# Taking out 124 unread products of TensorE from a layer of experts, attention and experts

**Trace summary.** One profiled execution on the slowest core, in us unless ns is written; L12 is line 12 of the kernel. 1 busy time (PEld: TensorE's weight loads), 2 busy tenths in 40 slices (PEclk: granted clock), 3 DMA queues, 4 the chain that ended last, 5 costly groups with the idle time before them and its releaser, 6 DMA issues.

```text
span 1633.2 us, 36231 instructions
## 1 busy us (share of the span) xinstructions
PE 1376.5 (84%) x11734; PEld 1204.5 (74%) x11734; DVE 1085.7 (66%) x3464; ACT 662.5 (41%) x1422; POOL 796.5 (49%) x984
## 2 busy tenths in 40 slices
PE   2969899999998898989879898889987978899650
PEld 2868888899998566966568565869975658799650
DVE  4577775885455787587875777648558977774433
ACT  2333332555665443334323444225644423356330
POOL 4466466656665420032018400486655435566746
PEclk9979999999999999899989999899999998999785
DMA  3634233657568312331223302335673448666765
GB/s 117 204 113 130 87 97 109 207 168 181 178 189 191 97 53 70 106 113 57 66 72 109 93 21 82 113 97 178 184 184 115 128 152 275 191 159 198 202 196 169
DMA packets 175696, 222.48 MB, mean 136 GB/s; under 512 B 18864, under 2 KB 156208, under 8 KB 175152
## 3 DMA queue, kind: packets, MB, share of 16 engines
q1 hardware_dynamic: 131552, 121.69, 22.9%
q0 software_dynamic: 28416, 77.63, 19.5%
q10 hardware_dynamic: 15568, 20.97, 3.7%
HBM read 123.76 MB, written 96.47 MB: 135 GB/s over the span
## 4 chain that ended last, share of the span: by engine, by line
PE 54%; DVE 22%; POOL 8%; issue 7%; DMA 4%; ACT 3%; SPq 0%; PEldq 0%; ACTq 0%; DVEq 0%; POOLq 0%; PEld 0%
PE bank L1728 10%; PE bank L1729 9%; PE bank L1730 9%; PE bank L1711 7%; PE bank L1793 4%; PE bank L2150 3%; DVE bn_stats L1298 2%; PE bank L1976 2%; DVE score_maxima L1590 2%; POOL expert_gate_up_high L822 2%; DVE score_maxima L1645 2%; POOL rows_and_results L841 2%; PE bank L1770 1%; PE bank L1772 1%; PE bank L2077 1%
## 5 line engine op out<-in xcount | busy, mean ns | idle before, releaser
L841 POOL DMA_INDIRECT rows_and_results<-normalised_by_token,rows_of_slots x336 | 319.5, 951 | 168.3 <-PE bank L1711 104.1
L783 POOL DMA_INDIRECT gathered_results<-slot_results,slot x160 | 153.6, 960 | 300.2 <-DVE combined_rows L1551 203.4
L1728 PE MATMUL bank<-expert_gate_up_high,rows_transposed_high 128*128 x672 | 207.1, 308 | 40.2 <-DVE rows_transposed_low L1483 38.8
L1483 DVE TENSOR_TENSOR rows_transposed_low<-bank,rows_transposed_high 128x512 fp32r<-128x512 f32 x168 | 115.7, 689 | 133.1 <-ACT rows_transposed_high L978 132.9
L1729 PE MATMUL bank<-expert_gate_up_low,rows_transposed_high 128*128 x672 | 191.7, 285 | 0.0
L1730 PE MATMUL bank<-expert_gate_up_high,rows_transposed_low 128*128 x672 | 191.4, 285 | 0.0
L1728 PEld LDWEIGHTS bank<-expert_gate_up_high,rows_transposed_high 128*128 128x128 f32 x672 | 130.1, 194 | 46.0 <-issue 45.2
L1728 PE MATMUL bank<-rows_transposed_high,shared_gate_up_high 128*128 128x256 f32 x512 | 163.1, 319 | 0.8 <-DVE hidden_work L1213 0.8
L856 POOL TENSOR_SCALAR keys_high<-iota,place_in_page_of_choice 128x128 fp32r<-128x128 f32 x74 | 44.5, 601 | 236.5 <-issue 175.0
L1729 PE MATMUL bank<-rows_transposed_low,shared_gate_up_high 128*128 128x256 f32 x512 | 156.3, 305 | 0.0
L1730 PE MATMUL bank<-rows_transposed_high,shared_gate_up_low 128*128 128x256 f32 x512 | 156.0, 305 | 0.0
(11 more groups left out here) (288 smaller groups left out, 4017.9 us busy)
## 6 DMA issues: line engine op xcount, KB each, us to landing
slot_results<-rows_and_results SPq DMA_DIRECT2D x120, 256.0 KB
partial_sums<-rows_and_results SPq DMA_DIRECT2D x96, 256.0 KB, 2.2
rows_and_results<-partial_sums SPq DMA_DIRECT2D x72, 256.0 KB, 4.1
normalised_by_token<-normalised_rows SPq DMA_DIRECT2D x64, 256.0 KB, 3.2
slot_results<-rows_and_results ACTq DMA_DIRECT2D x48, 256.0 KB
rows_and_results<-in_L_attn_hidden_states SPq DMA_DIRECT2D x32, 256.0 KB, 3.5
rows_and_results<-normalised_by_token,rows_of_slots POOLq DMA_INDIRECT x336
expert_down_low<-expert_down_low_parts ACTq DMA_DIRECT2D x2, 2048.0 KB, 9.0
```

The lines of the kernel that those rows point to most:

```text
L783: gp.indirect_dma_start(into[:, t, k, :], None, ys[part], bass.IndirectOffsetOnAxis(ap=slot[:, b, k, 2 * i + t:2 * i + t + 1], axis=0))\
L841: gp.indirect_dma_start(rows[:, i % NS, t, :], None, norm_d[0:(part["batches"][-1] + 1) * S], bass.IndirectOffsetOnAxis(ap=listed[:, page: ...
L1483: dve.tensor_tensor(flat(xt_l[:, k]), bank[k][:], flat(xt_h[:, k]).bitcast(F32), ALU.subtract)\
L1728: pe.matmul(out_, lh, rh, start=first, stop=False)
```

**Old kernel.**

| what | value |
|---|---|
| median of 3 runs (lowest to highest) | 1631.35 us (1630.28 to 1639.32) |
| the profiled execution's own time | 1635.52 us |
| its span | 1633.2 us |
| TensorE busy (PE) | 1376.5 us, 84% |
| VectorE busy (DVE) | 1085.7 us, 66% |
| ScalarE busy (ACT) | 662.5 us, 41% |
| GpSimd busy (POOL) | 796.5 us, 49% |
| chain that ended last, by engine | PE 54%, DVE 22%, POOL 8%, issue 7%, DMA 4%, ACT 3% |
| mean granted clock of TensorE | 0.93 of full |

**Task.**

```python
x = x + 0.5 * ffn(layernorm(x))
x = x + attn(layernorm(x))
x = x + 0.5 * ffn(layernorm(x))

def attn(h):      # h: (4, 2048, 256)
    initial, remaining = h[:, :256], h[:, 256:]
    comp = relu(initial @ W1 + b1) @ W2 + b2
    comp = comp.reshape(B, 64, 4, D).mean(axis=2)
    return concat([causal_self_attn(initial), cross_attn(remaining, comp)], axis=1)

def ffn(h):
    topk_scores, topk_idx = top_k(h @ router_w.T + router_bias, 2)
    weights = softmax(topk_scores)
    ...
    return routed + (silu(h @ sh_gate.T) * (h @ sh_up.T)) @ sh_down.T
```

**Patch.** The helper and its seven calls go. Nothing else in the program is changed.

```diff
-            def keep_busy(into, n):
-
-                for _ in range(n):
-                    pe.matmul(into[:].rearrange("p (a k) -> p a k", k=P), ones_b[:],
-                              mask_q[:].unsqueeze(1).broadcast_to([P, 4, P]), start=True, stop=True)
-
...
                     if i == PB + 1 and ph["opens"]:
-                        keep_busy(bank[2], 9)
                         rows_turned(ph["opens"], 0)
-                        keep_busy(bank[2], 5)
                         queries(ph["opens"], 0)
...
             def experts(ph):
-                keep_busy(bank[2], 16 if table_late(ph) else 4)
                 pe.wait_ge(table_ready.sem, ph["parts"][0]["table"])
...
                 if ph["opens"]:
                     rows_turned(ph["opens"], 0)
-                    keep_busy(bank[2], 6)
                     queries(ph["opens"], 0)
...
                 compressed(b)
-                keep_busy(bank[0], 6)
                 self_scores(ph["a"], b, 1)
...
                 pe.wait_ge(s_vc.sem, s_vc.done(b))
-                keep_busy(bank[0], 6)
                 pe.wait_ge(s_mx.sem, s_mx.done(b))
                 turn_maxima(a)
```

**After the run.** Slower: a run takes 1.1% more time than it did.

| | median of 8 runs (lowest to highest) |
|---|---|
| before | 1630.26 us (1616.84 to 1639.32) |
| after | 1645.74 us (1641.70 to 1657.35) |
| ratio, 95% interval | 1.0111 (1.0082 to 1.0141) |

The change costs 1.1%, about 18 us (0.0111 x 1630; the medians alone lie 15.5 us apart). The two profiled executions differ by less, 1633.2 against 1643.4 us of span, as the one of after came 7.7 us earlier to the last product ahead of the first experts' phase (271.9 against 279.7 us), in code that the change doesn't touch.

A forecast was written before the change was run, and what follows sets the result against it. Where the change acts, the prediction took VectorE's low parts and maxima to set the pace while TensorE waits. From 1631 us, 11 clock falls add 13 and products on the path save 3: 1641 us, range 1631 to 1654.

The forecast's parts named there:

- Slower, by the clock falling in the opened gaps: Without the products, gaps of 2 to 6 us open and TensorE's clock falls to 1.2 GHz; 13 us lost.
- Hardly any of the products on the path, 3 us saved: At phase edges and attention starts, the 124 products take about 30 us of TensorE's time; removal saves 3 us.
- the one place where the prediction saw them on the path: At 905.28 us, with the clock already low, six products take 2.77 us and no wait is left.
- About 11 falls at 17 places, 3.6 us each, some 40 us at the half level: Gaps open at 17 places, the clock falls at about 11; each fall lasts 3.6 us at 1.2 GHz.
- 1.2 us a fall, a third of its length: Average cost of a fall, between 1.8 us on TensorE's path and 0.5 us under VectorE; 11 cost 13 us.
- The 0.5 us for a fall where VectorE sets the pace: From first wave of scores to second: 4.57 us with the fall, 4.03 without, so 0.5 us a fall.
- The sum, 1641 us: Whole kernel: 1631 + 13 for falls - 3 for products on the path = 1641 us.
- The other side, 1624 us (falls hidden in waits, products on the path): Falls in waits ended by VectorE or DMA cost 0.2 us each; removed half-clock products save 10 us: 1624 us.

**Why the prediction held, with two of its terms off.**

The main cause: with the unread products out, TensorE's clock falls to its half level of 1.2 GHz in or shortly behind the waits for VectorE at the start of each attention phase, and the products that follow run slowly. In the turned scores and values of self attention, where TensorE is busy for 96 to 97% of the time, the mean granted clock went from 1.00 to 0.76 to 0.90 and the time from 67.3 to 76.8 us in the four phases, 9.5 of the 18 us lost. With only 24 of the 124 products put back, six in the last wait ahead of this stage in each phase, the stage was back at full clock and 67.2 us, and the kernel's ratio to before was 1.0056 (1.0014 to 1.0098) instead of 1.0111 (1.0082 to 1.0141). With all 124 kept but cut from 512 columns to 4, the kernel stayed at 1.0097 (1.0066 to 1.0128): the instructions without the work brought back nothing that the intervals show. In the traces of six kernels, with four such stages each, 11 of the 12 stages with the six wide products ahead of them ran at full clock, and none of the 12 without.

The other stages named below: an opening is the stretch from the last transpose of an attention phase's first rows to the first product of its context, the first scores run from there to the first turned score, and an experts' start is the first 300 products of an experts' phase.

- **Slower, by the clock falling in the opened gaps.** Right. The Trainium skill, "TensorE: Matmul & The Clock Gate", section "HAM oscillation — how this bites in real kernels", describes waits for a DMA in which the array falls back to the slow clock, so that the next group of products starts slow. The trace agrees, for waits on VectorE, in the first attention phase: after 2.34 us of idle time ahead of the maxima's transposes the two took 0.66 us, with six products in that wait 0.44. In the second phase the fall came later, 0.9 us into the turned scores.
- **Hardly any of the products on the path, 3 us saved.** Right in kind: in the second attention phase it is 4.03 us from the first wave of scores to the second with and without them, and 2.00 us of idle time stand where they were. At the one place where the prediction saw them on the path, in the third phase, the same way took 3.78 us instead of 4.57, 0.8 us saved. The 3 us in all were not measured by themselves.
- **About 11 falls at 17 places, 3.6 us each, some 40 us at the half level.** Too little. A stretch of width w at a mean clock c has spent 2 (1 - c) w at the half level; over openings, first scores, turned scores and experts' starts that gives about 103 us after against 13 before, 90 us more.
- **1.2 us a fall, a third of its length.** Too much on average: 18 us of net loss for 90 us is a fifth. The first scores wait for VectorE's maxima and lost 1.6 us with 24 us more at half clock (without the third phase, which was long in the trace of before already, 1.6 us with 14); in the openings it was 5.2 us for 19, in the turned scores 9.5 us for 29. The 0.5 us for a fall where VectorE sets the pace was read from that 4.57 us step, whose delay came from the unread products themselves, so it could not be the price of a fall without them. And the prediction did not see that the half level would reach from the last waits into the turned scores, where TensorE sets most of the pace. Even there it cost a third and not half of its length, as waits inside the stage went: from the first four products of the second wave to the next ones it is 1.03 us before and 0.38 after, in the first phase.
- **The sum, 1641 us.** 1645.7 measured, inside the range of 1631 to 1654. The two errors, more time at the half level and less cost for each microsecond of it, partly cancelled, which was luck.
- **The other side, 1624 us (falls hidden in waits, products on the path).** It did not come: the falls were not hidden in the stage behind the waits.

Of the 5.2 us of the openings 4.6 came back when their products alone were put back (19.1 us in all against 18.5 before), though the whole time of that kernel (ratio 1.0098, 1.0058 to 1.0138) doesn't show it. The 1.6 us each of first scores and experts' starts are read from single traces and were not tested alone; in the four kernels with a part of the products put back, or all of them four columns wide, the experts' starts, still without the wide products, were 2.1 to 3.3 us longer than before.

**What to carry to other kernels.**

Work that nobody reads can be worth its time when it fills a wait of TensorE ahead of a stretch that TensorE sets: look at the granted clock of the stretch behind the wait, not at the wait. Price a fall of the clock by what limits the stretch in which it lasts; here one us at the half level cost about 0.1 us in a stage that waits for VectorE and 0.33 us in one where TensorE is busy nearly all the time. Where one place carries most of the loss, fill that one first: 24 of the 124 products brought back all of it in the stage behind them (9.5 us), and about half of the kernel's by the ratios, whose intervals overlap.

**What was unexpected of the hardware.**

Waits of much the same length ended differently. In the first attention phase of the kernel after, the clock fell in a wait of 2.34 us: the two transposes behind it took 0.66 us. In the fourth, behind a wait of 2.34 us too, they took 0.41, and only the products after them were slow (0.59 us for the first four, 0.39 at full clock). In the second, the four mask products ahead of a wait of 2.02 us were slow (1.03 us) and the transposes behind it were not (0.41); the turned scores began at full speed, and the clock fell 0.9 us into them, while TensorE worked:

```profile
725.99 0.39 PE L2065 MATMUL bank<-queries_high,keys_high 32*128 32x256 f32 x4 [0.47 <-ACT score_maxima_transposed L1051]
...
727.26 1.03 PE L2071 MATMUL bank<-mask_key_query,identity_bf 128*128 128x256 bf16 x4
```

So the products right behind a wait do not yet tell whether it costs the clock; the granted clock of the whole stretch does.

In the first phase the clock then stayed low in part of a stage in which TensorE was busy for 96% of 19.57 us (mean granted clock 0.79). The Trainium skill, "TensorE: Matmul & The Clock Gate", section "What's actually happening", says that the throttled clock is the default state and activity releases it. The trace agrees in that TensorE's products came back to full speed while it worked: the four mask products of a wave of turned scores take 1.03 us at 546.58 us and 0.61 us at 555.30 us, in the same stage. With the six products put back in the wait ahead of the stage, the first four take 0.61 us already.
